# Attention and expert MLP over eight sequences: value matmuls of two chunks joined in every odd step, row maxima regrouped by three and one

**Profile.** One profiled execution on the slowest core, in us unless ns is written; L12 is line 12 of the kernel. 1 busy time (PEld: TensorE's weight loads), 2 busy tenths in 40 slices (PEclk: granted clock), 3 DMA queues, 4 the chain that ended last, 5 costly groups with the idle time before them and its releaser, 6 DMA issues.

```text
span 655.6 us, 9349 instructions
## 1 busy us (share of the span) xinstructions
PE 598.1 (91%) x2926; PEld 377.7 (58%) x2926; DVE 361.0 (55%) x860; ACT 332.4 (51%) x537; POOL 327.8 (50%) x418
## 2 busy tenths in 40 slices
PE   0467888799999999999999999999999999999996
PEld 0354444455766566655666566665666576655564
DVE  4587667675356625564356635574456634575323
ACT  5223334245654565455664565455654565356454
POOL 5776453558526872568526863568524520043011
PEclk9998899799999999999999999999999999999999
DMA  7553555004530335205530345105520244000211
GB/s 85 68 133 83 138 103 131 10 9 110 148 75 18 67 93 148 47 8 135 135 69 13 74 111 140 31 9 140 139 60 9 65 123 120 18 16 26 72 50 32
DMA packets 52723, 50.17 MB, mean 77 GB/s; under 512 B 26115, under 2 KB 37187, under 8 KB 52675
## 3 DMA queue, kind: packets, MB, share of 16 engines
q1 hardware_dynamic: 48578, 45.37, 25.0%
q0 software_dynamic: 4096, 4.20, 7.4%
HBM read 7.47 MB, written 4.19 MB: 18 GB/s over the span
## 4 chain that ended last, share of the span: by engine, by line
PE 83%; DVE 7%; issue 5%; POOL 2%; ACT 2%; DVEq 1%; DMA 0%; POOLq 0%; ACTq 0%
PE Y L737 20%; PE S L718 11%; PE S L719 9%; PE F L834 8%; PE M L792 8%; PE S L792 5%; PE T L763 5%; PE F L839 4%; PE F L812 4%; PE T L768 2%; PE F L820 2%; POOL G L494 1%; DVE pm L1023 1%; PE F L823 1%; DVE M L1020 1%
## 5 line engine op out<-in xcount | busy, mean ns | idle before, releaser
L636 ACT ACTIVATE prob<-S 128x1024 f32<-128x1024 f32 (+2 forms) x160 | 143.2, 895 | 144.7 <-PE S L719 142.9
L737 PE MATMUL Y<-prob,X 128*64 128x512 f32 (+3 forms) x640 | 160.9, 559 | 0.0
L494 POOL DMA_INDIRECT G<-in_table,rows_all x128 | 126.2, 986 | 29.4 <-issue 24.8
L718 PE MATMUL S<-Q,K 128*128 128x512 f32 (+1 forms) x320 | 129.2, 408 | 12.7 <-issue 7.5
L719 PE MATMUL S<-Q,K 128*128 128x512 f32 (+1 forms) x320 | 116.8, 369 | 0.0
L1023 DVE TENSOR_REDUCE pm<-M 128x1 f32<-128x512 f32 x88 | 60.7, 689 | 65.6 <-PE M L792 65.2
L1023 DVE TENSOR_REDUCE pm<-S 128x1 f32<-128x512 f32 x104 | 70.4, 687 | 40.3 <-PE S L792 40.0
L718 PEld LDWEIGHTS S<-Q,K 128*128 128x128 f32 x320 | 60.9, 190 | 35.4 <-issue 22.2
L792 PEld LDWEIGHTS M<-K,Q 128*128 128x128 f32 x145 | 27.7, 191 | 85.1 <-issue 41.1
L792 PE MATMUL M<-K,Q 128*128 128x512 f32 (+2 forms) x145 | 68.7, 474 | 0.3 <-DVE pm L1023 0.3
L623 ACT ACTIVATE hid<-F,wexp 128x256 f32<-128x256 f32 x112 | 47.0, 470 | 39.7 <-PE F L834 39.5
(11 more groups left out here) (145 smaller groups left out, 833.1 us busy)
## 6 DMA issues: line engine op xcount, KB each, us to landing
K<-QKh SPq DMA_DIRECT2D x64, 128.0 KB
Q<-QKh SPq DMA_DIRECT2D x64, 128.0 KB
wexp<-experts SPq DMA_DIRECT2D x60, 129.0 KB, 2.3
K<-QKl SPq DMA_DIRECT2D x32, 128.0 KB
Q<-QKl SPq DMA_DIRECT2D x32, 128.0 KB
H<-G SPq DMA_DIRECT2D x8, 512.0 KB, 3.2
out<-O SPq DMA_DIRECT2D x32, 128.0 KB, 2.0
G<-in_table,rows_all POOLq DMA_INDIRECT x128, 3.4
```

Of the source, the lines that this page charges most:

```text
L494: nc.gpsimd.indirect_dma_start(out=G[nb % 2][:, t, :], out_offset=None, in_=table_rows, in_offset=bass.IndirectOffsetOnAxis(ap=rows_all[:, ...
L636: nc.scalar.activation(prob[s % PBUF][:, first:end], S[s % 2][:, first:end], ACT.Exp).then_inc(p_ready, 1)
L718: nc.tensor.matmul(dst, K1[par][:, ks], Q1[par][:, qs], start=True, stop=False)
L737: ins = nc.tensor.matmul(Y[D * half:D * half + D, q0:q0 + w], X[par][:, part[0], :], prob[s % PBUF][:, col:col + w], start=first and not ( ...
```

**Starting point.**

- median of 3 runs: 657.59 us (655.83 to 657.72)
- the profiled execution: 657.48 us, span 655.6 us
- PE busy: 598.1 us, 91% of the span
- PEld busy: 377.7 us, 58%
- DVE busy: 361.0 us, 55%
- ACT busy: 332.4 us, 51%
- POOL busy: 327.8 us, 50%
- chain that ended last: PE 83%, DVE 7%, issue 5%, POOL 2%, ACT 2%
- mean granted TensorE clock: 0.988

**Task.**

```python
h = table_slice[ids]                       # (8, 2048, 64), gathered rows
x = layernorm(h)
q, k = rope_parts(x @ Wq_comp), rope_parts(x @ Wkv_comp)   # head size 64
v = (x @ Wkv_comp) @ Wv
w = softmax(where(causal, q @ k.T / 8, -inf))
h = h + w @ v
y = relu(layernorm(h) @ Wi.T + bi)         # width 128
for l in range(2):                         # one routed expert per 256 tokens, and a shared one
    y = relu(y @ Ws[l].T + bs[l] + y @ Wr[l, e].T + br[l, e] + y)
out = h + y @ Wo.T + bo
```

**Modification.** The value matmuls of chunks s-3 and s-2 are issued one after the other at point 1 of every odd step, and none in even steps. The maxima of a prepared sequence are three pieces in each odd step and one in each even step, from step 11 to step 30 (10 of the next iteration). `early` says how many pieces stand at point 0, in a borrowed bank: at most two, and none where a step has one piece; so one piece per step is left at point 1, in bank M. The four mT transposes move to point 1 of steps 12, 16, 22 and 30.

```diff
--- before.py
+++ after.py
@@ -79,7 +79,7 @@
 
 
 
-MT_AT = (12.5, 16, NS + 2, NS + 9.5)
+MT_AT = (12.5, 16.5, NS + 2.5, NS + 10.5)
 T_STEADY = ([(3 * c + 4, 0, "xT", c) for c in range(BLOCKS)] + [(3 * c + 5, 0, "proj", c) for c in range(BLOCKS)]
             + [(3 * c + 7, 1, "qkT", c) for c in range(BLOCKS)]
             + [(int(s), int(s % 1 > 0), "mT", c) for c, s in enumerate(MT_AT)])
@@ -100,10 +100,7 @@
 OPENING = sum(1 for e in T_ALL if e[0] == -1)
 
 
-MAX_AT = {11: 3, 12: 1,
-          13: 2, 14: 3, 15: 3,
-          16: 2, 17: 3, 18: 2, 19: 3, NS: 1, NS + 1: 1,
-          NS + 2: 2, NS + 3: 1, NS + 4: 2, NS + 5: 2, NS + 6: 2, NS + 7: 3, NS + 8: 3, NS + 9: 1}
+MAX_AT = {s: 3 if s % 2 else 1 for s in range(11, NS + 11)}
 MAX_OPEN = {8: 4, 9: 4, 10: 4, NS: 3, NS + 1: 3, NS + 2: 3, NS + 3: 3,
             NS + 4: 2, NS + 5: 3, NS + 6: 3, NS + 7: 3, NS + 8: 3, NS + 9: 2}
 assert all(sum(table.values()) == NM for table in (MAX_AT, MAX_OPEN))
@@ -329,10 +326,14 @@
             return ([(n, b + 1, False) for n in piece_at(b + 1, s)] if prepares else []) + (
                 [(n, b, True) for n in piece_at(b, NS + s)] if attends else [])
 
+        def early(todo):
+
+            return min(2, (len(todo) + 1) // 2) if len(todo) > 1 else 0
+
         def borrowed(b, s):
 
             todo = pieces(b, s)
-            return todo[:(len(todo) + 1) // 2] if len(todo) > 1 else []
+            return todo[:early(todo)]
 
         first_banks = [S[1][:, 0:QB], S[1][:, QB:2 * QB], M[:, :], S[0][:, 0:QB], S[0][:, QB:2 * QB]]
 
@@ -849,12 +850,13 @@
                 if attends:
                     scores(b, par, s)
                 todo = [(n, nb, par if left else 1 - par) for n, nb, left in pieces(b, s)]
-                half = (len(todo) + 1) // 2
+                half = early(todo)
                 for point in range(2):
-                    if point == 1:
-                        lb, lpar, ls = lagging(b, par, s, LAG)
-                        if exists(lb):
-                            values(lb, lpar, ls)
+                    if point == 1 and s % 2 == 1:
+                        for lag in (LAG + 1, LAG):
+                            lb, lpar, ls = lagging(b, par, s, lag)
+                            if exists(lb):
+                                values(lb, lpar, ls)
                     now = todo[half:] if point else todo[:half]
                     if now:
                         piece(*now.pop(0), b, s)
```

**After the run.** Run time went up by 10.0%.

The changed kernel takes 722.41 us (720.43 to 726.20, 4 runs) against 657.44 us in the same comparison: ratio 1.0996, 95% interval 1.0966 to 1.1025. It is 10% slower. The profiled execution has a span of 721.2 us, before 655.6: 65.6 us more.

What follows compares the result with a forecast made beforehand. The prediction took TensorE, busy for 91% of the span, to bound the kernel. Its terms, 657.6 - 32 + 39 + 7 + 12, made 684 us, set to 680 because stalls overlap in part; range 661 to 698.

Steps and rivals of the forecast that it cites:

- The main cause: Even steps: with no value matmuls there, TensorE waits more, and each stall adds to the time; 58 us in all.
- mT behind its own piece: Steps 12, 16, 22, 30, point 1: mT directly follows the last maxima piece, about 1.4 us stall, 28 times: 39 us.
- collisions with the qkT turn on bank T: Single T bank: mT after qkT waits 0.5 us more, six times; qkT after mT 0.6, seven times: 7 us.
- ScalarE at bank F: Steps 14 and 18: two MLP stages on bank F parted by one piece, 0.9 us wait, 14 times: 12 us.
- The first step that failed: Value matmuls joined in odd steps: each saved switch gives 0.40 us, 80 pairs take 32 us off the time.
- the 0.15 us within a group: End of a value group: two matmuls take 0.43 us, four 1.01, so 0.15 us goes beyond its pace.
- ahead of a group: Entry to the value matmuls: M matmul and first value matmul start 0.43 us apart against about 0.23: 0.20 us more.
- The second step that failed: TensorE's waits: a stall added there is added to the time at its length; no term for the clock.
- The rival that fell: Short steps: ScalarE and VectorE run ahead, halving 58 us of waits; a switch saves 0.46 us: 650 us; faster had chance 0.09.

**Why the prediction was right in direction and too small in size.**

The prediction gave 680 us, range 661 to 698, and the kernel took 722.41.

**The main cause, which it had right.** The change takes away what stood between a producer on VectorE or ScalarE and TensorE's use of its result, and so uncovers waits of TensorE, the engine that bounds the kernel, in the even steps. Per steady iteration at full clock TensorE is now idle 9.1 us; before the change it was 1.0 us. From the first value matmul of the first sequence to that of the last, the stretch grew from 516.1 to 572.7 us, 56.6 us; TensorE's idle time in it grew from 17.8 to 73.8 us, 56.0 us. The opening added 5.9 us and the tail 3.1.

**mT behind its own piece.** The prediction read that the last piece of each block and the transpose that needs it would stand side by side with nothing to cover VectorE's reduction, 28 times: 39 us, and 7 us for collisions with the qkT turn on bank T. Measured: mT waits 35.9 us for the maxima and 8.8 us for QKl, and qkT waits 2.5 us for mT's copy, 47 us, of which 4 were there before. The term holds. With the maxima regrouped and the value matmuls left in every step the kernel took 707.20 us; moving mT one half step on, so that it no longer follows its piece directly, took that to 683.69.

**ScalarE at bank F.** Foretold 12 us, measured 11.2 us in the two largest waits (6.1 and 5.1 us). They stand in steps 14 and 18, as named, and the size holds.

**The first step that failed: what joining gives in all.** It was put at 0.40 us for each pair, 32 us in all, from the spacing of starts around one value group. The switch has that size. Between starts and without the waits, in an iteration at full clock, the value matmuls took 18.5 us before and 16.4 after, and the matmuls directly ahead of and behind their groups took 4.0 us beyond their pace before and 2.2 after (pace: 0.23 us for 512 columns, 0.11 for 128). That is 3.9 us for ten pairs. The parts were other than read: the 0.15 us within a group holds, but ahead of a group it is 0.11 us on average and not 0.20, and behind it 0.09 and not 0.05. What failed is to take the saving off the time in full. TensorE's whole busy time falls only by 1.9 us per iteration, about 15 us for eight sequences, because the matmuls beside the waits took 3.1 us beyond their pace where they took 0.7 before. In the flow a 512-column matmul starts 0.23 us behind the last one though each is shown as 0.40 us long; ahead of a wait it counts in full.

Joining run alone, with the maxima and mT as before, made the kernel 4.95% slower (690.24 us): it saved 2.1 us of busy time per iteration and opened 5.5 us of waits, since the value matmuls of every second step had been the cover for VectorE and ScalarE. Of what it uncovers the prediction had priced the waits at bank F alone. In the change itself the total is 10.0%, less than 4.95% and the 7.27% of the regrouping together, so the two parts share some of their loss.

**The second step that failed: a wait costs more than its length.** The prediction added waits as bare idle time and put the clock at nothing. But TensorE's granted clock falls to 0.50, its 1.2 GHz level, behind some of them, and stays there while the engine is fully busy. Iterations at a mean clock of 0.95 to 0.96 take 82.5 to 82.7 us, those at 0.99 to 1.00 take 79.3 to 79.5. With five matmuls of filler ahead of each mT, 140 in all, the falls in the steady iterations vanished and the kernel took 704.63 us instead of 722.41. So about 18 us of the loss is the clock, the largest term that the sum did not have. It may be a little more: in the first iteration the clock is lower than before even with filler (0.89 against 0.92). The Trainium skill, page "TensorE: Matmul & The Clock Gate", section "Part 1: The HAM clock gate (the "warmup" mystery)", says that the default state is the throttled one and that activity releases it; the trace agrees, with 0.50 behind the waits and 1.00 after a busy stretch.

**The sum again.** The prediction's terms made 684 us, from which it took 4 for overlap. Measured: 657.4 us, with 47 us of waits at and behind mT less 4 that were there before, 11 at bank F, 5.5 for the copies of XT and the exponential, 18 by the clock and 15 of busy time back (31 by joining, less 16 beside the waits), comes to 657.4 + 43 + 11 + 5.5 + 18 - 15 = 720 us; 722.41 was measured. The 2 us left, and how much of the 9 us at the two ends belongs to which term, were not separated.

**The rival that fell.** That ScalarE and VectorE would run ahead in the short steps and halve the waits (650 us) did not happen: the waits came out at their full size.

**What to carry to other kernels.**

Before gathering work of the engine that bounds a kernel, ask what that work was covering: a group of independent matmuls between a producer and its consumer is worth the latency that it hides (here 5.5 us of idle time per iteration), and that can be more than its switching saves (2.1 us of busy time). In a table of a software pipeline, look for each consumer whose last producer has moved to the same point, and for two users of one bank at the same point; both were readable ahead of the run and came out at about their size. Moving the consumer on by half a step gives back only a part when its bank has other users there, so check the new neighbours too. And when waits of a microsecond or two appear on TensorE, read the granted clock behind them before adding up.

**What the runs showed of the hardware.**

Waits shorter than a step (about 4 us here) can be followed by a halved clock, and not always. In the iteration from 309.7 us the clock fell behind a wait of 1.46 us (with 0.40 us of idle time ahead of it, and between the two only four transposes of 0.66 us) and behind one of 2.18 us; in the one from 475.0 us waits at the same places, of 1.46 and 2.04 us, left it at 1.00, all in one execution. What decides between the two cases was not settled. Matmuls of no use, put into idle time, made the kernel 17.8 us faster.
